# First query tiles turned inside the scores, merge matrix in three other banks, and quantised rows turned by DMA transposes instead of TensorE

## What was changed

Attention, first batch: the query's first tile is turned after the context's first; query tiles 1 to 3 are turned in the middle of the scores of the tile before, into the banks of the later scores. The merge matrix's turns go to banks tr1, tr2, tr3, tr1. `mneg` is made by tiles, the first before the inverse deviations of rows 2 and 3. VectorE's lo parts of the first batch are put into another order. Ffn: for batches 1 to 7 TensorE's turns and ScalarE's copies go, and SyncE issues four DMA transposes per batch; the stores of hidden values move into the same sequence.

```diff
+                FIRST_TURNS = (0, T, 1, 2, 3, T + 1, T + 2, T + 3)
+                def turn_bank(n, g):
+                    if n == 0 and T <= g < 2 * T - 1:
+                        return mm[g - T + 1]
+                    return tr[0] if n == 0 and g == 2 * T - 1 else tr[g % 4]
+                FIRST_ROWS = ((0, 1), (1, 2), (2, T))
+                def merge_bank(k):
+                    return tr[1 + k % 3]
...
                 # gpsimd
-                    make_rstd1(0)
-                    make_mneg(0)
+                    first_rstd(0)
+                    first_rstd(1)
+                    first_mneg(0)
+                    first_rstd(2)
+                    for t in range(1, T):
+                        first_mneg(t)
...
                 # vector, first batch
                             mask_and_max(n, t)
                             if start:
-                                if t == 0:
-                                    transposed_lo(0, 2 * T - 1)
-                                else:
-                                    merge_lo(t - 1)
+                                if t:
+                                    probs_lo(n, t - 1)
+                                    for k in ((0,), (1,), (2, 3))[t - 1]:
+                                        merge_lo(k)
                                 invert_sum(n, t)
-                                probs_lo(n, t)
+                                if t < 2:
+                                    transposed_lo(0, T + 2 + t)
...
                         if start:
-                            merge_lo(T - 1)
-                            for k in range(T):
+                            probs_lo(n, T - 1)
+                            row_stats1(n + 1, 0, T)
+                            transposed_lo(n + 1, 0)
+                            row_bias1(n + 1)
+                            for k in range(1, T):
                                 transposed_lo(n + 1, k)
-                            row_stats1(n + 1, 0, T)
-                            row_bias1(n + 1)
...
                 # tensor, attention
                                 if n == 1:
-                                    pe.wait_ge(wm_ready, g + 1)
+                                    pe.wait_ge(wm_ready, (0, T, 2, 3)[g])
...
                         for t in range(T):
+                            if turn is not None and t == T // 2:
+                                transposes(0, turn)
...
-                        product(mm[k], qT_hi, qT_lo, cT_hi, cT_lo, k, s_done)
+                        product(mm[k], qT_hi, qT_lo, cT_hi, cT_lo, k, s_done,
+                                turn=T + k + 1 if n == 0 and k < T - 1 else None)
...
                 # sync, ffn
-                    for b in range(SPILL):
-                        for n in (2 * b, 2 * b + 1):
-                            sp.wait_ge(affine, T * (n + 1))
-                            if n == 0:
-                                sp.wait_ge(own_affine, T // 2)
-                            load(n + 2, n % 2, x_in)
-                        sp.wait_ge(hrun, b + 1)
-                        sp.dma_start(h_dram[b], hid[:, b, :]).then_inc(slot_free, 16)
-                        sp.wait_ge(slot_free, 16 * (SLOTS + b + 1))
+                    sp.wait_ge(affine, T)
+                    sp.wait_ge(own_affine, T // 2)
+                    load(2, 0, x_in)
+                    for n in range(1, B):
+                        sp.wait_ge(affine, T * (n + 1))
+                        if n + 2 < B:
+                            load(n + 2, n % 2, x_in)
+                        sp.wait_ge(ints, 2 * (n + 1))
+                        for t in range(T):
+                            sp.dma_start_transpose(xT[n % 2][:, :, t * P:(t + 1) * P], xi[:, t, :]).then_inc(xT_in[n % 2], 16)
+                        if n <= SPILL:
+                            sp.wait_ge(hrun, n)
+                            if n > 1:
+                                sp.wait_ge(slot_free, 16 * (SLOTS + n - 1))
+                            sp.dma_start(h_dram[n - 1], hid[:, n - 1, :]).then_inc(slot_free, 16)
...
                 # scalar, ffn
-                            if i == 8 and not last:
-                                take_xT(b + 1, 1 - p)
...
                 # vector, ffn: quantise
-                        if not static(b, 0):
-                            dve.wait_ge(turned, 2 * b)
+                        if static(b, 1):
+                            dve.wait_ge(turned, 2)
+                        elif not static(b, 0):
+                            dve.wait_ge(xT_in[1 - p], times(b, 2 - p, 64) - 64 * p)
...
                 # tensor, ffn
                         if i == 0:
-                            pe.wait_ge(xT_out, 2 * (b + 1))
+                            if static(b, 0):
+                                pe.wait_ge(xT_out, 2)
+                            else:
+                                pe.wait_ge(xT_in[p], times(b, p, 64) - 64 * (1 - p))
...
-                            if i == 6 and not static(b, B - 1):
-                                turn(b + 1, 1 - p)
```

More of the change, by code:

```diff
@@ L166, in attention, with turns @@
                 Q1_AFTER = ((), (0, 1), (2,), (3,))
+                FIRST_TURNS = (0, T, 1, 2, 3, T + 1, T + 2, T + 3)
+                def turns(n, g):
+                    return 2 * T * n + (FIRST_TURNS.index(g) if n == 0 else g) + 1
+                def turn_bank(n, g):
[5 more added lines that the diff above has]
+                    return tr[1 + k % 3]
                 def loads_of_x(n):
@@ L278, in _ @@
                         if n < B - 1:
-                            sp.wait_ge(mneg_made, n + 1)
+                            sp.wait_ge(mneg_made, T + n)
                             load_mask(n + 1)
@@ L314, in make_mneg, with first_mneg, first_rstd @@
                         gp.wait_ge(mask_in, 16 * (n + 1))
-                        if n:
-                            gp.wait_ge(masked, T * n)
+                        gp.wait_ge(masked, T * n)
                         nc.gpsimd.tensor_scalar(mneg[:], mk[:], MASKED, None, ALU.mult).then_inc(mneg_made, 1)
-                    def make_rstd1(n):
-                        if n == 0:
[L321 to L324, removed]
-                        else:
-                            gp.wait_ge(var1, T + n)
-                            nc.gpsimd.tensor_tensor(rstd1[:], ve1[:], minus_half[:], ALU.pow).then_inc(rstd1_made, 1)
+                    def first_mneg(t):
+                        if t == 0:
+                            gp.wait_ge(mask_in, 16)
+                        nc.gpsimd.tensor_scalar(mneg[:, t, :], mk[:, t, :], MASKED, None, ALU.mult).then_inc(mneg_made, 1)
+                    def first_rstd(k):
+                        a, b = FIRST_ROWS[k]
+                        gp.wait_ge(var1, k + 1)
+                        nc.gpsimd.tensor_tensor(rstd1[:, a:b], ve1[:, a:b], minus_half[:, a:b],
+                                                ALU.pow).then_inc(rstd1_made, 1)
+                    def make_rstd1(n):
+                        gp.wait_ge(var1, 3 + n)
+                        nc.gpsimd.tensor_tensor(rstd1[:], ve1[:], minus_half[:], ALU.pow).then_inc(rstd1_made, 1)
                     def make_rstd2(m):
@@ L368, in transposed_hi @@
                     def transposed_hi(n, g):
-                        act.wait_ge(t_done, 2 * T * n + g + 1)
+                        act.wait_ge(t_done, turns(n, g))
                         if n and g in (0, T):
@@ L373, in transposed_hi @@
                         r = slice(g % T * P, (g % T + 1) * P)
-                        nc.scalar.activation(dst[:, :, r], tr[g % 4][:].rearrange("p (h l) -> p h l", h=T),
+                        nc.scalar.activation(dst[:, :, r], turn_bank(n, g)[:].rearrange("p (h l) -> p h l", h=T),
                                              ACT.Copy).then_inc(t_hi, 1)
@@ L397, in merge_hi @@
                         act.wait_ge(wm_done, k + 1)
-                        nc.scalar.activation(wm_hi[:, k, :], tr[k][:], ACT.Copy).then_inc(wm_hid, 1)
+                        nc.scalar.activation(wm_hi[:, k, :], merge_bank(k)[:], ACT.Copy).then_inc(wm_hid, 1)
                     def norm1(n, t):
-                        act.wait_ge(nmr1_made, n + T if n else t + 1)
+                        act.wait_ge(nmr1_made, n + 3 if n else min(t, 2) + 1)
                         if n and t == 0:
@@ L432, in _ @@
                     nc.scalar.activation(expc[:, 0:1], minus_half[:, 0:1], ACT.Exp).then_inc(warmed, 1)
-                    for g in range(T + 1):
+                    for g in FIRST_TURNS[:T + 1]:
                         transposed_hi(0, g)
                     norm1(0, 1)
+                    transposed_hi(0, T + 1)
                     norm1(0, 2)
-                    transposed_hi(0, T + 1)
                     norm1(0, 3)
-                    transposed_hi(0, T + 2)
                     for n in range(B):
@@ L444, in _ @@
                             if start:
```

(81 more changed lines are left out.)

## The program it belongs to

```python
x = x + attention(ctx, ctx, layernorm(x), mask, W_merge, b_merge)
x = x + ffn(layernorm(x), clip_x, clip_down, w_gate, w_up, w_down)

# attention: scores = q @ k.T / sqrt(512); mask; softmax; @ v
#            out[b,d,o] = sum_l atted[b,l,d] * W_merge[o,l] + b_merge
# ffn:       xq = clip(round(x / s)) * s, s = sigmoid(clip_x) * max|x| / 127   (max over all batches)
#            h  = silu(xq @ wg_q.T) * (xq @ wu_q.T);  h quantised the same way;  h @ wd_q.T
```

## The kernel as it stood

| | |
|---|---|
| time, median of 3 runs | 579.25 us (579.19 to 579.32) |
| the profiled execution's own time | 579.35 us |
| its span | 577.6 us |
| mean granted TensorE clock | 0.976 |
| PE busy | 543.1 us (94%) |
| DVE busy | 454.3 us (79%) |
| ACT busy | 296.1 us (51%) |
| POOL busy | 148.8 us (26%) |

### Its profile

How to read it: one execution, slowest core, us unless ns; L and a number is a source line. 1 busy time by engine, 2 the same in 40 slices (tenths; PEclk the granted TensorE clock), 3 DMA queues, 4 the chain that set the end, 5 groups by cost and what they waited for, 6 DMA issues and landing times. The chain is left out here.

```text
span 577.6 us, 7625 instructions
## 1 busy us (share of the span) xinstructions
PE 543.1 (94%) x2610; PEld 359.9 (62%) x2610; DVE 454.3 (79%) x839; ACT 296.1 (51%) x431; POOL 148.8 (26%) x77
## 2 busy tenths in 40 slices
PE   6759999999999999999999499999999999699996
PEld 4547888888888888888888244444444444244442
DVE  5279889887988988889686557878777877599884
ACT  3356465545645556355431357556645743777520
POOL 1707454636545365463421000000000000000000
PEclk9969999999999999999999699999999999899999
DMA  8520535454354443441229513272060000779783
GB/s 306 184 74 1 133 136 183 136 189 88 119 174 128 170 124 121 165 134 74 48 112 150 186 73 170 104 273 73 12 260 0 0 0 2 269 269 396 244 288 153
DMA packets 47583, 82.59 MB, mean 143 GB/s; under 512 B 20416, under 2 KB 24512, under 8 KB 44992
## 3 DMA queue, kind: packets, MB, share of 16 engines
q1 hardware_dynamic: 47552, 82.20, 42.8%
HBM read 52.43 MB, written 25.43 MB: 135 GB/s over the span
## 5 line engine op out<-in xcount | busy, mean ns | idle before, releaser
L1176 PE MATMUL gu<-hid,gu_T 128*128 128x512 f16 x704 | 155.6, 383 | 0.8 <-DVE hid L1093 0.8
L1176 PEld LDWEIGHTS gu<-hid,gu_T 128*128 128x128 f16 x704 | 68.9, 99 | 84.1 <-issue 3.3
L1074 DVE SCALAR_TENSOR_TENSOR hid<-gu,gu_mul,hid 128x512 f32 (+1 forms) x88 | 65.2, 747 | 41.0 <-PE gu L1176 35.7
L996 ACT ACTIVATE hid<-gu,gu_mul 128x512 f32<-128x512 f32 x88 | 59.8, 686 | 70.4 <-PE gu L1176 64.9
L1210 PE MATMUL gu<-wd_T,gu_T 128*128 128x512 f16 x264 | 59.1, 385 | 5.0 <-DVE gu_T L1118 5.0
L546 DVE SCALAR_TENSOR_TENSOR p_lo<-probs,rinv,p_hi 128x512 fp32r<-128x512 f32 x32 | 39.8, 1243 | 21.4 <-ACT p_hi L386 21.0
L750 PE MATMUL mm<-cT_hi,qT_hi 128*128 128x512 f32 x128 | 51.2, 400 | 5.6 <-DVE qT_lo L484 5.6
L1022 ACT ACTIVATE h<-hid,inv 128x512 int8<-128x512 f32 (+3 forms) x32 | 44.2, 1456 | 17.9 <-DVE gu_T L1118 14.1
L1082 DVE TENSOR_REDUCE hmax<-hid 128x1 f32 (+2 forms) x48 | 53.1, 1119 | 0.0
L750 PE MATMUL mm<-wm_hi,p_hi 128*128 128x512 f32 x128 | 53.0, 414 | 0.0
L379 ACT ACTIVATE probs<-probs,nmax 128x512 f32<-128x512 f32 x32 | 23.2, 724 | 56.7 <-DVE nmax L537 56.7
(11 more groups left out here) (123 smaller groups left out, 958.6 us busy)
## 6 DMA issues: line engine op xcount, KB each, us to landing
h_dram<-hid SPq DMA_DIRECT2D x3, 2816.0 KB, 12.9
hid<-h_dram SPq DMA_DIRECT2D x3, 2816.0 KB, 14.0
cx<-in_ctx_dram SPq DMA_DIRECT2D x7, 1024.0 KB, 7.5
x<-in_x_dram SPq DMA_DIRECT2D x5, 1024.0 KB, 5.3
x_dram<-x SPq DMA_DIRECT2D x20, 256.0 KB, 2.4
xq<-x_dram SPq DMA_DIRECT2D x5, 1024.0 KB, 5.9
x<-x_dram SPq DMA_DIRECT2D x5, 1024.0 KB, 6.4
hid<-x_dram SPq DMA_DIRECT2D x4, 1024.0 KB, 6.5
```

Source lines behind the costliest of these rows:

```text
L996: nc.scalar.activation(silu[SILU_AT[i]], gu[2 * (i % 3)][:], ACT.Silu, scale=gu_mul[:, 0, i:i + 1]).then_inc(silu_done, 1)
L1074: nc.vector.scalar_tensor_tensor(hid[:, b % SLOTS, i * L:(i + 1) * L], gu[2 * (i % 3) + 1][:], gu_mul[:, 1, i:i + 1], silu[SILU_AT[i]], AL ...
L1176: last = nc.tensor.matmul(gu[2 * (i % 3) + g][:], gu_T[:, g, h, i * P:(i + 1) * P], xT[p][:, h, :], start=h == 0, stop=h == T - 1)
```

## Measured

Run time went down by 2.9%.

The changed kernel takes 562.10 us, median of four runs (561.59 to 563.03), against 579.22 us for the kernel before (578.79 to 579.32): a ratio of 0.9708, 95% interval 0.9691 to 0.9724, or 17.1 us less. The profiled execution took 561.62 us, its span is 559.8 us.

What follows compares the result with a forecast made beforehand. The prediction took TensorE to bound the kernel nearly everywhere. It summed 579.25 - 10 (first batch) - 6.2 (turns) + 4.5 (waits behind stores) = about 567.5 us, with a range of 562.5 to 573.0 us.

Steps and rivals of the forecast that it cites:

- The first batch gives 10 us: Attention, first batch: scores end at about 27 us, merge product starts near 32 us and not 41.60 us, 10 us less.
- The gain lasts to the end, TensorE bounds the rest: Work after the first batch: bound by TensorE, so the 10 us should last to the end.
- Seven turns of 0.89 us go, 6.2 us: Feed-forward part: seven turns of 0.89 us leave TensorE's chain, 6.2 us less, if the DMA transposes land before the next batch.
- TensorE waits about 2 us in each of three batches behind the stores, 4.5 us in all: Feed-forward, batches 2 to 4: transposes queued behind a store and a load land near 21 us, adding 4.5 us with lost clock.
- the 9 us of the forecast: Feed-forward part: rows are ready for the DMA transposes perhaps 9 us into a batch of 18.99 us.

## Review

### Why the prediction was right in direction and wrong in size

The main cause of the measured 17.1 us is the first batch. Before the change VectorE could mask only once GpSimd had made the mask's addends (24.49 us), and its later work, the halves of the merge matrix among it, came behind that: TensorE waited 6.6 us for those halves and 5.6 us for the query's. Afterwards it waits 4.9 us in the same stretch, its matmuls keep it busy 4.2 us less, and the scores of batch 1 start at 44.32 instead of 56.03 us. All of these 11.7 us last to the end, for the rest of attention takes 266.5 us in both traces. Some 1.4 us of them are luck: the first score product ran at full pace (one matmul every 0.23 us and not every 0.43 us) in this execution (2.96 us) and in no other that was traced: it took 4.40 us in the kernel before, 4.22 us in a second measurement of the changed kernel. The second cause is that seven turns of 0.89 us left TensorE's chain in the feed-forward part, 6.1 us, and none of it came back.

- *The first batch gives 10 us: scores end at about 27 us, some 4 us for the last tile, merge product near 32 us.* Right. In the second measurement of the changed kernel, whose first scores ran about as slowly as those of the kernel before, the scores ended near 27.19 us, the merge product started 4.35 us later at 31.54 us, and the scores of batch 1 came 10.1 us earlier than before. The first measurement gained 11.7 us by its faster start. With the first batch's change alone the kernel took 570.36 us, 9.2 us less than before. With the addends made late again, in one instruction, the merge product started 2.3 us later than in the second measurement (kernel 565.77 us), with the query turned behind the scores again 3.5 us later (566.16 us). So both are part of the mechanism. If the two add, an estimated 4 us of the 10 us are left for the merge matrix's banks, VectorE's new order and the earlier inverse deviations, which no run separates.
- *The gain lasts to the end, TensorE bounds the rest.* Right: no later wait grew.
- *Seven turns of 0.89 us go, 6.2 us.* Right: 6.1 us in the trace, and 5.9 us between the feed-forward parts of two traces from another chip, one with the turns and one with the transposes (their attention differs too, but ends before).
- *TensorE waits about 2 us in each of three batches behind the stores, 4.5 us in all.* This step failed: it waited 0 us, and it is the largest part of the miss of 5.4 us (567.5 against 562.10 us). The order in the queue was right, since with each store doubled TensorE waited 6.5 and 4.9 us for the transposes and the kernel took 14.4 us more. The rows were ready 8.8 us into the batch, close to the 9 us of the forecast. Two sizes were off. The store was taken to start 5 us into the batch, but batch 0 is longer than the others: before the change its first 56 matmuls took 14.59 us, so batch 1 started at 329.81 + 14.59 + 0.89 + 32/88 x 18.99 = 352.2 us, and the store at 355.0 us came 2.8 us into it, as it does after the change (342.71 against 339.94 us). And 12.9 us to landing was the median of three stores. The one issued at 355.0 us landed after 8.5 us; the two that took 12.9 and 14.0 us had a load issued some 0.4 us ahead of them. After the change a store takes 9.3 us. Store, load and transposes together were through 17.2 us after the batch's start (357.1 us), not 21 us, and the batch lasts 18.99 us.
- *562.5 to 573.0 us.* The time lies 0.4 us below the range. Its low end left no room for transposes without any wait together with a first batch as fast as the profiled one. Which side of that end the time falls on is luck: the same kernel measured again took 563.27 us.

The Trainium skill, DMA: Bandwidth & Descriptors, section "Queues, rings and completion order", says that on each DMA engine descriptors are consumed in ring order, and that SP owns one row of rings. The trace agrees: transposes issued behind a 2816 KB store and a load landed after 3.8 to 7.0 us, those with nothing ahead of them after 2.4 to 2.5 us, and a second store ahead of them made the longest take 15.0 us.

### What to carry to other kernels

The turns that left the bounding engine for a DMA queue cost nothing here, because they landed before they were needed. To forecast that, compare the end of everything that stands ahead of such a transfer in its queue with the start of its consumer, both counted from the same batch's start in the trace, and do not take the start of a batch from a mean length when the first batch is longer. Take the landing time of the transfer in question, too, and not the median of its group: here they were 8.5 and 12.9 us. The room was 1.8 to 2.6 us; one more store of 8.1 us in that queue, in each of three batches, gave back 14.4 us. In a first batch look for the latest input of the engine that others wait for: a 5.4 us instruction of GpSimd, made in tiles and placed ahead of what does not hurry, was worth 2.3 us at the merge product, and the query's turns in the middle of the scores 3.5 us.

### What the runs showed of the hardware that had not been expected

At the start of the program the matmuls run at half pace (one every 0.43 us and not every 0.23 us) for a time that differs between executions of the same attention code: full pace by 11 us, by 14.7 us and by 17.6 us in three traces, of which the first and the last end attention 2.9 us apart. The granted clock reads 1.00 in that stretch, so there the matmuls' own pitch has to be read. The Trainium skill, TensorE: Matmul & The Clock Gate, section "Wait — 56ns, not 53.3ns?", gives 426.7 ns from start to start of 512-column matmuls at 1.2 GHz; the 0.43 us of these traces agrees.

After the same wait of 2.5 us for the merge matrix the granted clock fell to 0.50 in some executions (the changed kernel, 30 to 32 us) and stayed at 1.00 in others (with the addends late, 28 to 41 us). From the start of the merge product to the scores of batch 1 the first takes 14.4 us, the second 13.0 us. After the same wait of 5.0 us ahead of the down product the granted clock of the next 4 us was 0.50 in four traces from one chip and 0.63 to 0.66 in the four others, and the 66 matmuls behind it took 17.1 to 17.4 and 15.7 to 15.9 us. A difference of 1 to 3 us between two runs of such a kernel is therefore to be looked for in the trace before it is put down to the edit.
